# Eleven dense matmuls instead of six at the start, and one load moved to another queue

## The diff under test

The six dense matmuls at the beginning become eleven, four, four and three into the same three banks. The load of `wkvq` is issued by ScalarE as its first instruction, ahead of the small `Exp`, and no longer by SyncE as its second load.

```diff
-WARM, WARM_NORM, WARM_FFN = 6, (10, 2), 7
+WARM, WARM_NORM, WARM_FFN = (4, 4, 3), (10, 2), 7
@@ SyncE
             load(xs[0:F, :, :], x_mix, "loaded_x")
-            load(wkvq_sb[:, :], wkvq, "loaded_wkvq")
             load(wb_sb[:, :, :], wbt, "loaded_wb")
             load(mask_sb[:, :, :], maskt, "loaded_wb")
@@ ScalarE
             a = nc.scalar
 
+            act.dma_start(wkvq_sb[:, :], wkvq).then_inc(s["loaded_wkvq"], 16)
             a.activation(wake[0:1, :], ones[0:1, 0:1], ACT.Exp).then_inc(s["ew_ready"], 1)
@@ TensorE
-            for b in (7, 3, 4):
-                keep_warm(bank[b], WARM // 3)
+            for b, n in zip((7, 3, 4), WARM):
+                keep_warm(bank[b], n)
```

## What the kernel has to compute

```python
def proj(w, b):                       # x: (64 channels, 256 positions, 4 heads) for each batch element
    return flatten(einsum('nclh,dc->ndlh', x, w) + b)
q, k, v = proj(Wq, bq), proj(Wk, bk), proj(Wv, bv)
ew  = exp(w_bias * local_mask)        # 256 x 256
ek  = exp(k)
num = einsum('ts,nsd->ntd', ew, ek * v)
den = einsum('ts,nsd->ntd', ew, ek)
h_mix = layernorm((sigmoid(q) * num / den) @ out_w + out_b + flatten(x)) * g + b
h_txt = text(emb_table[tokens])       # embedding rows, a convolution, two soft positions
h = concat([h_mix, h_txt])            # 333 x 256
h = h + attention(layernorm(h))
h = h + feed_forward(layernorm(h))
```

## The kernel as it stood

| | us |
|---|---|
| median of 3 executions | 81.14 |
| lowest and highest | 81.06, 81.47 |
| profiled execution, span of the slowest core (core 4) | 79.1 |
| profiled execution, spans of all cores | 77.6 to 79.1 |
| TensorE busy in the span | 70.6 (89%) |
| VectorE busy in the span | 53.2 (67%) |

### Its profile

The page is one execution under the profiler, slowest core; times in us unless marked ns, Lnnn a source line. Parts: engine busy times, 40 slices in busy tenths (PEclk is TensorE's granted clock), DMA queues, the critical chain, the costliest instruction groups (busy, mean ns, idle before and its releaser), DMA issues.

```text
span 79.1 us, 1580 instructions; the slowest of 8 cores (77.6 to 79.1 us)
## 1 busy us (share of the span) xinstructions
PE 70.6 (89%) x559; PEld 47.7 (60%) x562; DVE 53.2 (67%) x135; ACT 32.3 (41%) x75; POOL 31.7 (40%) x86
## 2 busy tenths in 40 slices
PE   5749999999787999999999999699999999999930
PEld 2149669998425994985445455444476467677910
DVE  4703401998996243955867879978997985965850
ACT  5102341551301146046775854457600058755400
POOL 4829430380445000213086677757700520473400
PEclk9999999999999999999999999999999999999999
DMA  0798598601999301101111110000000000000005
GB/s 0 170 194 259 138 278 343 263 1 16 180 134 200 79 1 36 28 11 32 32 32 38 32 32 0 0 8 0 0 8 0 0 0 0 0 0 0 0 4 168
DMA packets 3635, 5.38 MB, mean 68 GB/s; under 512 B 1042, under 2 KB 2412, under 8 KB 3628
## 3 DMA queue, kind: packets, MB, share of 16 engines
q1 hardware_dynamic: 3276, 4.09, 17.8%
q0 software_dynamic: 352, 1.20, 8.9%
HBM read 5.61 MB, written 0.34 MB: 75 GB/s over the span
## 4 chain that ended last, share of the span: by engine, by line
PE 66%; DVE 15%; ACT 6%; DMA 4%; issue 2%; POOL 1%; SPq 1%; DVEq 0%; ACTq 0%
PE banks L789 8%; PE banks L838 7%; PE banks L1069 7%; PE banks L949 6%; PE banks L777 5%; DMA wkvq_sb<-in_wkvq 4%; PE banks L1088 4%; PE banks L914 4%; PE banks L905 4%; PE banks L938 3%; ACT probs L443 3%; DVE mx L627 3%; PE banks L967 2%; PE banks L781 2%; PE banks L959 2%
## 5 line engine op out<-in xcount | busy, mean ns | idle before, releaser
L627 DVE TENSOR_REDUCE mx<-banks 111x2 f32<-111x222 f32 (+2 forms) x24 | 13.8, 612 | 4.6 <-PE banks L914 4.2
L443 ACT ACTIVATE probs<-banks 128x666 f32<-128x666 f32 (+2 forms) x24 | 11.0, 509 | 4.5 <-PE banks L938 4.4
L343 POOL TENSOR_SCALAR_AFFINE_SELECT probs<-probs 128x256 f32<-128x256 f32 (+1 forms) x24 | 8.9, 386 | 6.1 <-ACT probs L443 6.1
L766 PE MATMUL banks<-const-bfloat16-1.0 128*128 128x512 bf16 x25 | 7.7, 439 | 1.1 <-PEq L1160 0.8
L789 PEld LDWEIGHTS banks<-ew,ekv 128*128 128x128 f32 x32 | 6.4, 296 | 0.8 <-issue 0.8
L789 PE MATMUL banks<-ew,ekv 128*128 128x128 f32 x32 | 6.7, 391 | 0.0
L350 POOL TENSOR_TENSOR hTl<-hh,hTh 128x333 f16<-128x333 f32 x5 | 4.0, 804 | 6.6 <-ACT hTh L466 6.4
L838 PE MATMUL banks<-xlnT,wqkv_sb 128*128 128x128 f32 (+1 forms) x48 | 6.2, 279 | 0.0
L327 POOL TENSOR_SCALAR mhl<-mx 111x6 f16<-111x6 f32 x8 | 2.1, 258 | 10.3 <-DVE mx L627 10.1
L838 PEld LDWEIGHTS banks<-xlnT,wqkv_sb 128*128 128x128 f32 x48 | 5.7, 192 | 0.6 <-ACT xlnT L399 0.5
L949 PE MATMUL banks<-probs,V 128*32 128x333 f32 (+2 forms) x96 | 5.8, 345 | 0.0
(11 more groups left out here) (139 smaller groups left out, 140.8 us busy)
## 6 DMA issues: line engine op xcount, KB each, us to landing
wqkv_sb<-in_wqkv_t SPq DMA_DIRECT2D x1, 768.0 KB, 8.3
wgu_sb<-in_wgu POOLq DMA_DIRECT2D x1, 768.0 KB, 8.7
sel_sb<-in_select SPq DMA_DIRECT2D x1, 512.0 KB, 9.1
rows_sb<-in_rows SPq DMA_DIRECT2D x1, 384.0 KB, 5.7
wd_sb<-in_wd POOLq DMA_DIRECT2D x1, 384.0 KB, 10.7
xs<-in_x_mix SPq DMA_DIRECT2D x1, 256.0 KB, 4.0
wb_sb<-in_wbt SPq DMA_DIRECT2D x1, 256.0 KB, 3.5
xf<-in_x_flat SPq DMA_DIRECT2D x1, 256.0 KB, 5.2
```

The costliest lines, as they stand in the source:

```text
L343: g.affine_select(out=blk, in_=blk, compare_op=ALU.is_ge, fill=0.0, base=0, pattern=[[0, 2], [1, rows]], channel_multiplier=-1).then_inc(s ...
L443: a.activation(probs[0:rows, pr, :, QOFF[kt]:QOFF[kt] + QW[kt]], pair[0:rows, :].rearrange("p (e w) -> p e w", e=2)[:, :, off:off + QW[kt] ...
L627: last = v.tensor_reduce(mx[0:QT, pr, t, :], both[:, :, off:off + QT * (t + 1)], axis=AX.X, op=ALU.max)
L766: mm(dst, ones[:, 0:P], ones, start=True, stop=True)
```

## Forecast, written ahead of the run

The prediction took the latest embedding gather to bound the kernel, ending TensorE's gain there; an earlier landing would take some 0.5 us off 81.14 us. It forecast 80.6 us, range 79.9 to 81.5 us.

## Measured

Run time went up by 3.5%.

The changed kernel takes 83.88 us (median of four executions, 83.59 to 83.99) against 81.10 us before (median of four, 81.00 to 81.47). The ratio is 1.0347, 95% interval 1.0304 to 1.0390. The profiled execution has a span of 82.1 us on its slowest core, core 1; the cores' spans go from 79.9 to 82.1 us, against 77.6 to 79.1 us before.

What follows compares the result with a forecast made beforehand.

Steps and rivals of the forecast that it cites:

- eleven matmuls fill the idle time and lift the clock: Start of the kernel: five added matmuls, at most 0.45 us each, fill 1.54 us idling; key/value matmuls save 1.7 us.
- the latest gather sets the time: At the gathered embeddings: every core must finish, so TensorE's gain ends there; 0.69 us on core 4, none on core 2.
- the loads behind the mixer weights start one issue earlier: Sync queue: mixer weights leave it, loads behind start earlier; if the latest gather lands earlier too, some 0.5 us come off.
- a constant 9.86 us: From VectorE receiving gathered rows to attention transposes, read on core 0; gives 23.42 us on core 4, 24.13 on core 2.
- the way to the other side: Matmuls delay mixer 0.6 us at low clock on one core, or earlier loads delay gather as much: 81.7 us; slower 0.14.

## Afterwards

### Why the prediction was wrong

The forecast was 80.6 us, between 79.9 and 81.5 us; 83.88 us was measured. The main cause: the kernel waits for the gather of the embedding rows, which lands later than before, and on the cores that wait the clock of TensorE falls, so that the matrix work behind the rows runs at the lower clock level. The number that shows it: with the gather replaced by a plain load of 77 rows, the changed kernel takes 79.12 us and the kernel before 80.87 us. The gather costs the changed kernel 4.8 us (83.88 - 79.12) and the kernel before 0.2 us (81.10 - 80.87; by the ratio of 0.9957 on one chip, 0.35 us); the differences are between medians that were not taken side by side. The kernel before seems to pay more now and then: beside the experiments 13 of its 31 executions took over 82 us, up to 84.68 us, while none of the 22 executions without the gather, in any of the three kernels, took more than 81.16 us. Times over 82 us, which the kernel before shows now and then, the changed kernel showed in all four executions.

- Right: eleven matmuls fill the idle time and lift the clock ahead of the keys and values. These took 1.95 to 2.56 us on all eight cores after the change, against 3.75 us on seven of eight before. With a plain load in place of the gather the change gains 1.75 us (80.87 - 79.12).
- Right: the latest gather sets the time. The prediction said that TensorE's gain ends at the gather, and it does: TensorE is done with the first averages at 10.7 us on the slowest core and waits until 15.5 us.
- Wrong, the step that turned the sign: the prediction let the loads behind the mixer weights start one issue earlier and took from this that the latest gather would land earlier, for some 0.5 us of gain. It landed later. The eight cores handled the rows at 13.95 to 15.11 us, against 10.19 to 14.27 us before, and with the load of the mixer weights moved alone (six dense matmuls as before) at up to 15.56 us. That kernel took 84.45 us, and 80.57 us when the gather was left out as well, no more than the kernel before without the gather (80.87 us): what the moved load costs, it costs by the gather.
- Wrong, a step that was not seen as one: the prediction added a constant 9.86 us, from the handling of the rows to the attention's transposes, to each gather. It had read this from core 0, on which TensorE waited 0.50 us for the rows and the clock was back at the upper level (2.4 GHz) some 1.6 us after they were handled. After the change it was 10.87 to 12.19 us on the eight cores: TensorE had idled 2.97 to 4.92 us for the rows, and on the slowest core the granted clock stood at 0.50 (1.2 GHz) for the averages behind them, which took 2.00 and 1.92 us, not 1.10 and 1.05. With 18 dense matmuls filling the wait, a core whose rows came at 15.66 us kept a clock of 1.00 and needed 9.83 us. With the load moved alone two cores had their rows at the same time, 15.50 and 15.56 us: the one at the upper level needed 9.83 us, the one at the lower level 12.26 us.
- The Trainium skill's page "TensorE: Matmul & The Clock Gate", section "HAM oscillation — how this bites in real kernels", tells of a kernel whose stretches of matmuls are shorter than the waits for the next transfer, so that each stretch starts cold again; the trace of the changed kernel agrees, with 4.74 us of waiting and a granted clock of 0.50 behind it on the slowest core.
- Under-sized: the way to the other side was put at 81.7 us, as a delay of the mixer by 0.6 us through the five matmuls, or of the gather by as much. The first hardly mattered: the keys and values began at 4.73 to 5.49 us, before at 4.64 to 5.17 us. Against the core with the latest rows before, the slowest core after the change lost 0.84 us by the gather (15.11 - 14.27), about the size foreseen; the longer way from the rows to the transposes, 2.08 us (11.91 - 9.83), came on top. The moved load alone is enough: 84.45 us, against 83.88 us for both parts. What the eleven matmuls cost alone is not settled: three of four executions took 83.7 to 83.9 us and one 81.4 us, and the kernel before itself took 82.99 and 83.38 us in two of seven executions on that chip. One core with late rows at a low clock sets the time of all eight.

What stays open is why the gather lands later when the mixer weights come by ScalarE's queue. Late tokens are a part of it in the changed kernel: over its eight cores the gather was issued 1.0 us later in the mean, once the tokens were there, and then took 8.0 us to land, against 6.7 us before. They are not needed for it: with the convolution weights loaded in the freed second place, so that the big loads were issued when they were before, the gather was issued at 5.21 to 5.70 us, against 5.01 to 5.54 us before, and was still handled at up to 16.17 us, in a kernel of 84.27 us. A kernel that delays the gather by a known time and changes nothing else was not made; the attempt moved the tokens' load by only 0.11 us.

### What to carry to other kernels

A gain in front of a wait is worth nothing until the wait itself moves; ask what the faster engine will wait for next, and how long. When that engine is TensorE, price the work behind the wait at the lower clock level as well, since the early finish buys idle time. And on eight cores forecast the latest of eight landings, not the typical one: here moving one load of 48.8 KB between queues moved a small indirect transfer by more than the whole gain that was forecast (0.5 us).

### What the runs showed of the hardware

Cores that are neighbours seem to take turns. In the kernel that loads the mixer weights by ScalarE's queue and the convolution weights in their old place, the rows were handled at 16.09, 15.68, 15.28 and 16.17 us on cores 0, 2, 4 and 6, and at 11.69, 13.03, 12.81 and 11.89 us on cores 1, 3, 5 and 7. With the load of the mixer weights moved alone the pairs read 15.49 and 12.88, 13.90 and 15.50, 12.96 and 15.56, 14.83 and 13.27 us: one late core in each pair. One microsecond of the kernel with the moved load alone, cores 0 and 1 in this order and each counted from its own start, shows the same in the rate of the loads (last column, GB/s, from 8 to 9 us):

```profile
8.00:9.00 1.00, 1.00 (x6) 1.00 0.11 20
...
8.00:9.00 1.00, 1.00 (x7) 1.00 1.03 284
```

In all four pairs of that run the core with the later rows is at 20 to 64 GB/s in this microsecond and its neighbour at 274 to 291. The change did not bring this: in the kernel before cores 0, 2, 4 and 7 are at 24 to 71 GB/s there, their neighbours at 241 to 321, and the former have the later rows. Why the two cores of a pair differ so is not shown.

The scatter of the whole kernel comes with its gather: 17 executions of the kernel before lay between 80.78 and 84.68 us, eight with a plain load in its place, on the same chip, between 80.60 and 81.05 us.

The granted clock of a stretch can't be read alone. On core 4 of the kernel before it reads 1.00 throughout, while the keys and values take 3.75 us there and 2.02 us on core 0; only the durations tell the level there.

The clock also falls without a long wait. On core 0 of the kernel before TensorE had waited 1.30 us for the mixer weights and then worked without a gap on keys, values and queries when the granted clock went to 0.50 at about 7.4 us; it came back at about 14.1 us.
